# Two transformer blocks on one core: FFN sums begun bank by bank, and unread products in four of TensorE's waits

## What was changed

A new letter, f, makes two products of the bf16 identity with itself into bank 7, 128 columns wide, before the first V step writes that bank; nobody reads them. The first layer's list gets 8, 8, 8 and 10 of them at four places, which is 68 products; apart from that the letters keep their order. In the FFN the one wait for all four tiles is split: each bank starts as soon as its own two tiles are out. For the first chunk the wait on the normalized tiles, which used the same banks, is split in the same way.

```diff
-    "gnxxgnddqxzuigxjrunxmrumxgrdmdqzddqzuniSjrSmSuSuxrrmmSSSSxSSSSSSiSSddquzSrSSmSSuSrjSMSSSumSSurmS"
+    "gnxxgnddqxzuigxjrunxmrumxgrdmdqzddqzffffffffuniffffffffSjrSmSuSuxrrmmSSSSxSSSSSSiSSddquzffffffff"
+    "SrffffffffffSSmSSuSrjSMSSSumSSurmSvwrSTSSSvSSSwSTTSSSTTiSSTSSSSuSTrTSvTwTSSSVSMSSmTTSSjSSVTSTTSS"
...
 SIDE_TURNS = {"x": "X", "u": "U", "v": "V", "b": "BRANCH", "e": "XHAT", "r": "REM", "w": "VALUE", "m": "MID",
-              "g": "XSTATS", "n": "XNORM", "d": "DOWN", "q": "DSTD", "z": "DNORM", "i": "QT", "j": "KVT"}
+              "g": "XSTATS", "n": "XNORM", "d": "DOWN", "q": "DSTD", "z": "DNORM", "i": "QT", "j": "KVT",
+              "f": "WARM"}
...
+            def keep_busy(bank, n):
+
+                for _ in range(n):
+                    mm(ps[:, bank, 0:P], ident_bf[:], ident_bf[:], True, True)
...
+                    if o.kind == "WARM":
+                        keep_busy(PV_BANK, 2)
...
                 def down(u):
                     c, i = divmod(u, NI)
                     pe.wait_ge(f.lo, u + 1)
-                    if i == 0 and c > 0:
-                        pe.wait_ge(f.evac, TPC * c)
-                    if u == 0:
-                        pe.wait_ge(turn[k1].normed, NT - TPC)
-                    if i == 0:
-
-                        for bank in (4, 5):
-                            mm(ps[:, bank, :], zeros[:], w_gate[0:1, 0, 0:CH], True, False)
                     for t in range(TPC):
+                        if i == 0 and t % 2 == 0:
+                            if c > 0:
+                                pe.wait_ge(f.evac, TPC * (c - 1) + t + 2)
+                            else:
+                                pe.wait_ge(turn[k1].normed, 2 * TPC + t + 2)
+                            mm(ps[:, 4 + t // 2, :], zeros[:], w_gate[0:1, 0, 0:CH], True, False)
```

More of the change, by code:

```diff
@@ L94 @@
-    "VTTSSSTTTMVTSTSTSSTVTSTTVSTTTSVSSTTSTYTSTTSSSTTSTVTTTVTTTSMSTVTSSTSTSTVSSTTSSTVTSTSSTTVTTTVTMTTV"
-    "TYTTTTTTTVTTTVTTTVTTYTVTTTVTTTTTTTTVVVYY"
+    "gnxxgnddqxzuigxjrunxmrumxgrdmdqzddqzffffffffuniffffffffSjrSmSuSuxrrmmSSSSxSSSSSSiSSddquzffffffff"
+    "SrffffffffffSSmSSuSrjSMSSSumSSurmSvwrSTSSSvSSSwSTTSSSTTiSSTSSSSuSTrTSvTwTSSSVSMSSmTTSSjSSVTSTTSS"
+    "VSvSwSTTSTSSSTTVSSvwSmSSTSuSTurmSTrSvwSSSSTSTTSVTSSVSSTSTYSumSTrSTSVTTTSSTTSSTSVSTVTSTSTSTMSSTVS"
+    "TSmSTSuSTrSVTSSTTSuSrTSSTTVTSTSTSSvmwSTSTSTSSVSTmSTSSvwSSTVSTSTSVTTSSTTTSSSTTVTSSTSVSTSTSTSTSSTT"
@@ new lines @@
+    "VTSSSTSVTSSTSTSSTSTSTTVSTSTSSSVVMTSSSTSSTTYTSVTSSTSSTTTSSTVTSTSTSSTVTSTSSTTSTVTTSSSTTTSTVTSSTVTS"
+    "STTSTSSTVSTSSTTVSTSTSTSSTTSVTSSTTSSTVSSSTTTSVSTTSSTSTSVTSTSTSSTSVTTSTSSTSYTSVVSTMSTSSTSTSTVTSTST"
+    "STSSTSTVSTSTTSSTSVSTTSSSTTSTVTSTSVTTTSSSVTTSTSSTTVSTYTSTTSSTSTVSSTSTTSVTSTSTSSSTTSVTSSSTTSTVSTST"
+    "STSTSTVSTSTMSTVSSTSTSSTSTTVTSSTTSSSTVSTSSTSTSTVSTSSTSSTTVTSTSSTSTVMTTSSSSTVSSTTSTSVSTTSTSSSTVTST"
+    "VTSTSTSTSTSVSTTSTVSTTSTSSTSSVTSSTSTTSVTSTSSTSTVTSSTTSSTSVTSSTSTSTYTTSSTSTVTSTSTSVTTSSTSVSSTSSTST"
@@ new lines @@
+    "TVTSTTSYMTTVTTTSSTTSTVSTSTSVTTSSSTTSVTSTSTSSTSTVTSMTTSSTSTVTSSSTSTVSSSTTTSVTSTSTSSTTVTSSTTVTSTST"
+    "SSTVYTSTSTVTSTTSSTSTVSTTSTSTSTVVSTSTSTSTVSTSSTTSTVSTSSSTTTSVTSTTSSTSTSVTSTSYSTTSVMTTTSSSVTSTSSTT"
+    "SSVTSTTSSTSTSTSVTSTSSTVSTTTSSSTVTSTTSYTTTSTSSTVVTTSSTSSTVTTSSTSSTSTVSTSTTSSSTTVTTSSTVTSSTSTSTSVS"
+    "STTSSTVTSTSTSSTTSSTVTTSSSSTTSTVTTSTMSVSSTTSSTSTVTTVTTSTSSSTTVSSTSTSTSTVTSTSTVTTTSSSTTSTTVSTSTSTS"
+    "VTSSTTVTSTTSSTSTSSTVTSTSSTSTVTSTSSTTVTSTSSTTSSTVTTTSSSSTVTSTTSSVMTSTSTVTTTVTSSTTSTSVTTTVSTTSSTYS"
@@ L96 @@
+    "TTSTVSSTSTSTSTVSSTTTVTSTTSSTSTTSVSTSTSVSTTSTVTMSTTSSTSSTTVTTTVTSSTSSTTVTSTSTSTSTVTTTVSTTYTSSTSTS"
+    "TVTTTVTSSTSSTVTTSTVTSTSTSSTTSTTVTSVTTSSSTTTMVTSTSTSSTVTSTTVSTTTSVSSTTSTYTSTTSSSTTSTVTTTVTTTSMSTV"
+    "TSSTSTSTVSSTTSSTVTSTSSTTVTTTVTMTTVTYTTTTTTTVTTTVTTTVTTYTVTTTVTTTTTTTTVVVYY"
 )
```

## The computation

```python
x = x + _layernorm(_L0_attn_ref(_layernorm(x, axis=-1), ...), axis=-1)   # 16 heads, causal, low-rank q and kv
x = x + _layernorm(_L0_ffn_ref(_layernorm(x, axis=-1), ...), axis=-1)
x = x + _layernorm(_L1_attn_ref(_layernorm(x, axis=-1), ...), axis=-1)
x = x + _layernorm(_L1_ffn_ref(_layernorm(x, axis=-1), ...), axis=-1)

# the FFN: 256 -> 1024 -> 256, int8 weights with scales
gate = jax.nn.silu(_qmatmul(x, w_gate, s_gate))
up = _qmatmul(x, w_up, s_up)
fuse = gate * up
return _qmatmul(fuse, w_down, s_down)
```

## Where the time went without the edit

| | before |
|---|---|
| median of three runs | 1187.8 us |
| the profiled execution | 1183.1 us, span 1181.1 us |
| TensorE busy | 1119.9 us, 95% of the span |
| VectorE busy | 1000.7 us, 85% |
| ScalarE busy | 796.6 us, 67% |
| GpSimd busy | 351.0 us, 30% |
| chain that ended last | TensorE 70%, VectorE 18%, issue 5%, ScalarE 4% |

### One profiled run, no edit

How to read it: one execution, slowest core, us unless ns; L and a number is a source line. 1 busy time by engine, 2 the same in 40 slices (tenths; PEclk the granted TensorE clock), 3 DMA queues, 4 the chain that set the end, 5 groups by cost and what they waited for, 6 DMA issues and landing times.

```text
span 1181.1 us, 37129 instructions
## 1 busy us (share of the span) xinstructions
PE 1119.9 (95%) x15000; PEld 574.9 (49%) x15000; DVE 1000.7 (85%) x2642; ACT 796.6 (67%) x1614; POOL 351.0 (30%) x598
## 2 busy tenths in 40 slices
PE   6799999998999999999998999999999999999996
PEld 4334445544444444765563334445444445466654
DVE  6689999998998773896779999999989888549786
ACT  4556777888888897534543466878888888954332
POOL 5443111113101223443443321112121112434443
PEclk9889999999999999999999999999999999999998
DMA  5323422012000000102123330141120000000001
GB/s 181 109 82 98 129 63 70 16 37 55 12 2 3 3 3 3 37 1 67 28 67 83 105 87 16 32 93 30 30 56 3 3 3 3 4 2 1 19 18 36
DMA packets 32682, 49.93 MB, mean 42 GB/s; under 512 B 8130, under 2 KB 25300, under 8 KB 32503
## 3 DMA queue, kind: packets, MB, share of 16 engines
q1 hardware_dynamic: 26528, 42.31, 13.0%
q0 software_dynamic: 5408, 4.87, 1.6%
q10 hardware_dynamic: 576, 0.39, 0.1%
HBM read 32.44 MB, written 14.68 MB: 40 GB/s over the span
## 4 chain that ended last, share of the span: by engine, by line
PE 70%; DVE 18%; issue 5%; ACT 4%; POOL 2%; DMA 0%; POOLq 0%; ACTq 0%; DVEq 0%
PE ps L1143 68%; DVE m_tile L999 5%; DVE ps L1001 3%; DVE k_stack L1089 2%; DVE k_stack L1092 2%; DVE stats L874 1%; ACT region_p L796 1%; PE ps L1313 1%; PE ps L1138 1%; POOL q_stack L657 1%; ACT k_stack L760 1%; DVE region_p L911 1%; DVE region_p L887 1%; DVE rem L928 1%; DVE region_p L1080 1%
## 5 line engine op out<-in xcount | busy, mean ns | idle before, releaser
L796 ACT ACTIVATE region_p<-ps 128x512 f32<-128x512 f32 (+3 forms) x1280 | 591.3, 539 | 132.7 <-PE ps L1143 128.2
L999 DVE TENSOR_REDUCE m_tile<-ps 128x1 f32<-128x512 f32 x768 | 497.5, 684 | 31.5 <-PE ps L1143 29.5
L1143 PE MATMUL ps<-q_stack,k_stack 99*32 99x512 bf16 (+3 forms) x5120 | 403.8, 348 | 10.0 <-ACT region_p L796 6.6
L1143 PE MATMUL ps<-k_stack,q_stack 96*32 96x512 bf16 (+3 forms) x5120 | 397.5, 350 | 13.5 <-ACT k_stack L760 3.2
L1143 PE MATMUL ps<-region_p,v_all 128*17 128x512 f32 (+3 forms) x2560 | 290.2, 528 | 3.1 <-POOL region_p L662 2.8
L1001 DVE CUSTOM_DVE_ANT_0 ps<-ps,causal 128x128 f32<-128x128 f32 (+3 forms) x512 | 247.7, 498 | 33.3 <-PE ps L1143 30.7
L1143 PEld LDWEIGHTS ps<-k_stack,q_stack 96*32 96x32 bf16 x5120 | 140.2, 96 | 193.5 <-DVE m_tile L999 51.0
L1143 PEld LDWEIGHTS ps<-q_stack,k_stack 99*32 99x32 bf16 x5120 | 140.5, 95 | 192.6 <-ACT region_p L796 112.9
L662 POOL TENSOR_SCALAR_AFFINE_SELECT region_p<-region_p 128x512 f32<-128x512 f32 x128 | 81.5, 638 | 261.5 <-ACT region_p L796 255.2
L1143 PE MATMUL ps<-region_a,w_ffn 128*128 128x512 f16 x512 | 120.3, 379 | 1.3 <-DVE region_a L919 1.3
L835 ACT ACTIVATE k_stack<-ps,cols 128x512 f32<-128x512 f32 x64 | 44.1, 689 | 111.2 <-PE ps L1143 111.0
(11 more groups left out here) (150 smaller groups left out, 892.5 us busy)
## 6 DMA issues: line engine op xcount, KB each, us to landing
k_parts<-parts SPq DMA_DIRECT2D x16, 384.0 KB, 2.6
q_parts<-parts SPq DMA_DIRECT2D x16, 384.0 KB, 2.6
q_stack<-q_parts SPq DMA_DIRECT2D x32, 192.0 KB, 3.4
k_stack<-k_parts SPq DMA_DIRECT2D x32, 192.0 KB, 3.6
q_stack<-q_parts SPq DMA_DIRECT2D x32, 128.0 KB, 3.3
k_stack<-k_parts SPq DMA_DIRECT2D x32, 128.0 KB, 3.3
X<-in_x SPq DMA_DIRECT2D x4, 512.0 KB, 7.5
q_stack<-q_parts SPq DMA_DIRECT2D x32, 64.0 KB, 3.2
```

The source lines that it names most:

```text
L796: nc.scalar.activation(probs[:, o.j % SLOTS, o.h, o.off:CH], psT[:, o.k % TBANKS, o.off:CH], ACT.Exp, scale=SCALE).then_inc(s.exp_done, 1)
L999: nc.vector.tensor_reduce(maximum, scores, AX.X, ALU.max).then_inc(s.ring_free, 1)
L1143: return pe.matmul(o, a, b, start=first, stop=last)
```

## Forecast, written ahead of the run

TensorE was taken as busy nearly without a break from about 100 us, so time it loses mostly reaches the end: 1187.8 - 2.8 (front) - 3.5 (FFN) = 1181.5 us, range 1177 to 1187.

## Timing with the edit

The kernel needs nearly the same time, 0.49% less.

The kernel after takes 1180.32 us (median of ten runs, 1175.61 to 1181.92); the kernel before took 1186.49 us in ten runs (1180.74 to 1188.83). The ratio of the two sets of runs is 0.9951, with a 95% interval of 0.9936 to 0.9966. By that ratio the kernel takes 5.8 us less (4.0 to 7.6 us); the plain difference of the two medians is 6.2 us.

What follows compares the result with a forecast made beforehand.

Steps and rivals of the forecast that it cites:

- The front: First layer's front: the products hold TensorE's clock at least mostly; 2.8 us counted of at most 4.7 us.
- The maximum: First layer's front: 9.3 us of TensorE's busy time at half speed, so 4.7 us at most would come back.
- the three stretches that it added up: TensorE at half clock in the front: 40 to 44 us, 60 to 63 us and 2.3 us of 63 to 67 us.
- the chain through VectorE, ScalarE and transfers: In the front, this chain, with VectorE limiting much of what follows, leaves 2.8 of the 4.7 us.
- The FFN: FFN: starting a bank after two of four evictions shortens TensorE's waits; 3.5 us counted.
- six waits of about 0.6 us: FFN: TensorE waits six times for the fourth scaled eviction, 3.7 us together; the split takes up to 0.83 us from each.
- a pace set by TensorE: FFN: TensorE paces this stage, so 3.5 us of the 3.7 us of waits are counted as gain.
- The largest chance, 0.50: Whole kernel: faster by over 0.5%, chance 0.50; within 0.5% had 0.45, slower by over 0.5% had 0.05.

## Review

### Why the prediction was right in its total and wrong in one term

**The main cause.** TensorE's granted clock no longer falls to half (1.2 of 2.4 GHz) in the first layer's front. Before, it was 0.50 over 40 to 44 us and over 60 to 63 us; after, it is 1.00 in both, in the one traced execution of each. With the unread products alone the front ended 3.2 us sooner and the kernel took 3.3 us less (1.2 to 5.6). With the split wait of the FFN alone it took 0.9 us less (interval from 3.0 less to 0.9 more), and the trace puts that part at 1.35 us, all of it in layer 1. The two waits before the first fall, in the kernel before:

```profile
32.76 1.98 PE L1143 MATMUL ps<-region_a,w_attn 128*128 128x512 f32 x4 [1.48 <-ACT k_stack L760]
...
36.45 0.24 PE L1143 MATMUL ps<-k_stack,q_stack 96*32 96x128 bf16 x4 [1.26 <-ACT k_stack L760]
```

The Trainium skill ("TensorE: Matmul & The Clock Gate", section "HAM oscillation — how this bites in real kernels") describes the same course: products after a wait for data start at a throttled clock. The traces here agree, with shorter waits than the 3 to 5 us of that page's case: 0.50 behind waits of 1.48 and 1.26 us, and 1.00 with 16 products ahead of each, although one wait of 1.87 us for a transfer is left there.

**The front: mechanism right, size nearly so, in part by luck.** The prediction let the clock hold and counted 2.8 of at most 4.7 us; in the trace VectorE's instructions start 3.27 us earlier at 75 us. The maximum was read too low: the three stretches that it added up leave out the half-clock time just beside them.

```profile
36.00:40.00 4.00, 3.02 (x18) 0.75 0.02 4
...
44.00:49.00 5.00, 4.19 (x57) 0.92 0.38 129
...
58.00:60.00 2.00, 2.00 (x10) 0.63 0.00 0
```

With these, the clock was at half for about 13.6 us and not 9.3 us, so at most about 6.7 us could come back. About half of that did, where the prediction counted on 60% of its smaller maximum. Each pair of waits has its own fall: with products in the first two places only, the clock was 1.00 over 40 to 44 us and 0.50 over 60 to 63 us; with the last two only, the other way round. The second pair is worth 2.4 us, the first pair only 0.9 us.

**What the forecast of the front did not see.** The prediction took off a part of the gain for the chain through VectorE, ScalarE and transfers, with VectorE as the main limit. The part that was lost shows in the transfers. In after, the store of the first queries lands late. SyncE's transfers before, and then in after (the load L460 or L461 is issued when the store has landed):

```profile
27.13 0.36 SPq L492 DMA_DIRECT2D q_parts<-parts  x1
28.75 0.36 SPq L492 DMA_DIRECT2D k_parts<-parts  x1
29.71 1.88 SPq L460 DMA_DIRECT2D q_stack<-q_parts  x3
```

```profile
27.00 0.36 SPq L493 DMA_DIRECT2D q_parts<-parts  x1
28.63 0.36 SPq L493 DMA_DIRECT2D k_parts<-parts  x1
31.30 1.88 SPq L461 DMA_DIRECT2D q_stack<-q_parts  x3
```

From 27.13 to 29.71 us are 2.58 us, from 27.00 to 31.30 us 4.30 us. VectorE's instructions at 38 us start 1.4 us later for it than in the kernel before; by 50 us the full clock has made up 2.3 us, which leaves the 0.9 us. The unread products start at 31.00 us, 1.4 us after the store would have landed had it taken 2.58 us, so it is not their running that holds it up. In after, a transfer of instructions falls into that store. The transfers of 27 to 32 us in after (queue and kind: packets, MB, share):

```profile
q8 instruction: 1, 0.02, 1.7%
...
q_parts<-parts SPq DMA_DIRECT2D x1, 384.0 KB, 4.3
```

In the kernel before that block came at 37.5 us, when no store was under way. The position held in every trace: with the block at 27.4 to 29.0 us (three kernels, all with narrow products in the first two places) the store took 4.1 to 4.4 us; with the block at 22.6, 34.4 or 37 to 38 us it took 2.6 us; with the block at 34.4 us a load took 4.2 us and not 3.1. The Trainium skill ("Runtime: NRT & Kernel Launch", section "Instruction fetch mechanics") says that instructions are refilled in blocks of 16 KiB and that crossing a block's end is mostly hidden. The size agrees with the 0.02 MB shown; that its cost is hidden does not fit these traces for another transfer that it meets, which ends 1.1 to 1.8 us later. That the block's place is what makes the store late is borne out by these traces and not shown apart: no run moved the block and nothing else.

**The FFN: the term that was mis-sized.** Forecast were 3.5 us, six waits of about 0.6 us for VectorE's fourth eviction, each at a chunk's start and each gained whole, at a pace set by TensorE; the trace shows 1.4 us. Four things went wrong in that step.

- Two of the six waits for the eviction are no chunk starts. They stand at the start of layer 1's attention (0.68 and 0.37 us), and this 1.0 us of waiting is still there after.
- Of layer 0's chunk starts only the first had a wait. At the next the zero products followed without one, and there the split costs 0.2 us, since two zero products side by side are cheaper than two apart: 0.53 us from start to start of the next product, against 0.31 us each with a gap of 0.1 us ahead of the second. TensorE's timeline before in layer 0, then of after in layer 1:

```profile
559.27 0.60 PE L1143 MATMUL ps<-w_ffn,zeros 1*128 1x512 bf16 x2
559.80 0.39 PE L1143 MATMUL ps<-w_ffn,k_stack 128*128 128x256 bf16 x2
```

```profile
1093.11 0.37 PE L1144 MATMUL ps<-w_ffn,zeros 1*128 1x512 bf16 x1
1093.42 0.39 PE L1144 MATMUL ps<-w_ffn,k_stack 128*128 128x256 bf16 x2
...
1094.18 0.39 PE L1144 MATMUL ps<-w_ffn,zeros 1*128 1x512 bf16 x1
1094.50 0.39 PE L1144 MATMUL ps<-w_ffn,k_stack 128*128 128x256 bf16 x2
```

- The first wait of layer 0 was taken away and given back. TensorE came 0.46 us sooner to the transposes at 536.86 us and waited there 1.57 us for VectorE's normalization, with the split wait alone, where it had waited 1.12 us. VectorE, which also does the next layer's statistics in that stage, was busy 17.75 of the 18 us from 519 to 537 us, so it sets the pace there. TensorE waits for that normalization twice more, 0.61 us at 574.92 us and 0.43 us at 608.89 us; with the split wait alone these waits are 0.39 and 0.21 us, so the 0.2 us that the split costs vanishes there as well. Over the whole stage TensorE is the busier engine (97.4 of the 101 us from 519 to 620 us, VectorE 75.1 us), but what it gains or loses between these waits does not get past them. TensorE's timeline before:

```profile
520.72 0.59 PE L1143 MATMUL ps<-w_ffn,zeros 1*128 1x512 bf16 x2 [0.67 <-DVE region_p L1080]
...
536.86 1.32 PE L1138 MATMUL ps<-ident,region_p 128*128 128x128 f32 x8 [1.12 <-DVE region_p L911]
```

- In layer 1 each of three waits of 0.68 us is gone and brings 0.45 us: 0.68 less the 0.2 us of the split. The first of them, before:

```profile
1097.53 0.59 PE L1143 MATMUL ps<-w_ffn,zeros 1*128 1x512 bf16 x2 [0.68 <-DVE region_p L1080]
```

**The total.** 6.3 us were forecast and 5.8 us measured. The FFN came out 2.1 us too high and the front 0.5 us too low; another 0.6 us comes between 75 and 500 us, part of it from a shorter issue wait near 155 us (1.31 us before, 0.96 us after), which nothing in the change explains. Such waits differ from kernel to kernel: one near 770 us took 0.62 us before, 0.50 us in after, and is absent with the products alone. The traces' terms add up to 5.0 us, and the other 0.8 us lies within the interval of the measured gain and is not accounted for. So the total is nearer than its terms because their errors partly cancel, which is luck. The largest chance, 0.50, stood on a gain of over 0.5%; the measured 0.49%, with 0.34 to 0.64% allowed, lies on that border and does not decide it.

### What to carry to other kernels

A wait of an engine is worth what the engine behind it lets through: follow the first instruction that waits next, on the same engine, before counting the wait as gain, and check at which places a row of summed waits really stands. Where the clock falls behind short waits, unread products in them can pay more than the waits themselves, but put them in with few instructions and look at what else moves in the instruction stream. Compare traces by the lead of an engine whose list is unchanged, that is by how much earlier each of its instructions starts: in the front two traces with the same products agreed within 0.1 us (3.27 and 3.19 us), when whole runs of one kernel differ by 6 us.

### What was not expected of the hardware

- TensorE's first products run slow. With 32 unread products ahead of them, the first eight 213-column products took 1.61 us, and 2.92 us in the kernel before; that execution was 1.8 us ahead by 20 us. The granted clock's row says 1.00 over 9 to 13 us in the kernel before, but the trace has no entry of the clock that early: its first one, at full, begins at 14.1 us there and at 8.6 us with the 32 products, just where the products become fast. Half clock until then fits and is not recorded.
- The clock differs between executions of one kernel. Of ten runs of after, four had a mean granted clock of 0.995 to 0.997 and took 1175.6 to 1177.9 us; six had 0.988 to 0.994 and took 1180.1 to 1181.9 us. The profiled one is of the first kind, so its front is the good case. Where the clock fell in the others is not recorded.
- Where a 16 KB block of instructions came beside a 384 KB store, the store landed 1.7 us later (4.30 us against 2.58 us); that the block is the cause is not shown apart.
